# A two-layer decoder on one core: the linear-attention weight split moved between engines, and the softmax inverse spread in f16

## The diff under test

The four pieces are no longer split by GpSimd. Each is cut into four quarters of 512 columns; in tiles 2 to 9 and 11 to 18 ScalarE casts one quarter to its high part, between its copy of the gathered rows and the tanh, and VectorE subtracts it for the low part. The loads into staging stay where they are. In the cross attentions the reciprocal is scaled by 512 and split into a high and a low f16 part by two further VectorE operations, the spreading matmuls take f16 operands, two accumulated for each one before, and the scale is taken out in the multiplication that follows.

```diff
+    inv = sb("inv", [TOK, 8])
+    inv16 = [sb(f"inv16_{j}", [TOK, 2, 8], F16) for j in range(2)]
+    ident16 = sb("ident16", [TOK, TOK], F16)
...
             for c in range(4):
-                for g in range(2):
-                    ins = nc.tensor.matmul(bank[g * DH:(g + 1) * DH, 7 - parity, c * TOK:(c + 1) * TOK],
-                                           inv[:, parity, 2 * c + g:2 * c + g + 1].to_broadcast([TOK, DH]),
-                                           n.ident[0:TOK, 0:TOK], start=True, stop=True)
+                for j in range(2):
+                    for g in range(2):
+                        ins = nc.tensor.matmul(
+                            bank[g * DH:(g + 1) * DH, 7 - parity, c * TOK:(c + 1) * TOK],
+                            inv16[j][:, parity, 2 * c + g:2 * c + g + 1].to_broadcast([TOK, DH]), ident16[:],
+                            start=j == 0, stop=j == 1)
...
+        nc.vector.tensor_copy(ident16[:], n.ident[0:TOK, 0:TOK])
...
-            nc.vector.reciprocal(inv[:, parity, :], total[:, parity, :]).then_inc(S("inv"), 1)
+            nc.vector.reciprocal(inv[:], total[:, parity, :])
+            dve.drain()
+            nc.vector.tensor_scalar(inv16[0][:, parity, :], inv[:], INV_SCALE, None, ALU.mult)
+            dve.drain()
+            nc.vector.scalar_tensor_tensor(out=inv16[1][:, parity, :], in0=inv[:], scalar=INV_SCALE,
+                                           in1=inv16[0][:, parity, :], op0=ALU.mult, op1=ALU.subtract) \
+                .then_inc(S("inv"), 1)
...
-            nc.vector.tensor_tensor(normal[:], bank[:, 6 + parity, 0:4 * TOK], normal[:], ALU.mult) \
+            nc.vector.scalar_tensor_tensor(out=normal[:], in0=bank[:, 6 + parity, 0:4 * TOK],
+                                           scalar=1.0 / INV_SCALE, in1=normal[:], op0=ALU.mult, op1=ALU.mult) \
                 .then_inc(S("normal"), 1)
...
+    quarters = {2 + i + (i >= 8): divmod(i, 4) for i in range(16)}
...
             scatter(s)
-            if s in (2, 5, 13, 17):
-                j = (2, 5, 13, 17).index(s)
-                stream_split(pool, n, linear_pieces(n)[j:j + 1])
...
             if s + 2 < TILES:
                 copy_rows(s + 2)
+            if s in quarters:
+                j, part = quarters[s]
+                raw, high, _ = quarter(j, part)
+                act.wait_ge(n.landed[(first_piece + j) % 2], 16 * ((first_piece + j) // 2 + 1))
+                nc.scalar.copy(high, raw).then_inc(n.split_hi, 1)
             if s + 1 < TILES:
                 gate(s + 1)
...
             if s + 2 < TILES:
                 low_rows(s + 2)
+            if s in quarters:
+                j, part = quarters[s]
+                raw, high, low = quarter(j, part)
+                dve.wait_ge(n.split_hi, highs + 4 * j + part + 1)
+                ins = nc.vector.tensor_tensor(low, raw, high, ALU.subtract)
+                if part == 3:
+                    ins.then_inc(n.split, 1)
             if s + 1 < TILES:
                 make_hidden(s + 1)
```

More of the change, by code:

```diff
@@ L74 @@
 CROSS1_SPLIT = LINEAR_SPLIT + 5
+INV_SCALE = 512.0
 PLAN = SLOTS + TILES + 7 + 4 * NB + TILES
@@ L696, in cross_attention @@
     total = sb("total", [TOK, 2, 8])
-    inv = sb("inv", [TOK, 2, 8])
+    inv = sb("inv", [TOK, 8])
+    inv16 = [sb(f"inv16_{j}", [TOK, 2, 8], F16) for j in range(2)]
+    ident16 = sb("ident16", [TOK, TOK], F16)
     y = n.x
@@ L1253, in experts, with quarter @@
     per_wave = NB // WAVES
+    first_piece, highs = n.cut, n.lows
+    n.cut += 4
+    quarters = {2 + i + (i >= 8): divmod(i, 4) for i in range(16)}
+    def quarter(j, part):
+        _, (high, low), _, _ = linear_pieces(n)[j]
+        cols = slice(512 * part, 512 * (part + 1))
+        return n.staging[:, (first_piece + j) % 2, cols], high[:, cols], low[0][2][:, cols]
     def span(s):
```

## The program it belongs to

```python
x = _layernorm(x + _L0_attn_ref(x, ...))                 # gated recurrence and its FFN
x = _layernorm(x + _L0_xattn_ref(x, ctx_768, ...))       # cross attention, 16 heads, masked
x = _layernorm(x + _L0_ffn_ref(x, gate_w, w1, w3, w2))   # 8 experts, 2 per token
x = _layernorm(x + _L1_attn_ref(x, w_qkv, w_out, b_out)) # linear attention
x = _layernorm(x + _L1_xattn_ref(x, ctx_768, ...))       # cross attention, 8 heads
x = _layernorm(x + _L1_ffn_ref(x, ...))                  # quantised FFN

# both cross attentions
dots = jnp.einsum('bhnd,bhmd->bhnm', q, k) * scale
attn = jax.nn.softmax(dots, axis=-1)
out = jnp.einsum('bhnm,bhmd->bhnd', attn, v)

# the experts
expert_weights, expert_indices = jax.lax.top_k(scores, K)
h = jax.nn.silu(xe @ w1[e].T) * (xe @ w3[e].T)
out = h @ w2[e].T

# the linear attention, whose weights are split during the experts
q, k, v = jnp.split(x @ w_qkv, 3, axis=-1)
```

## Baseline

| what | value |
|---|---|
| median of 3 runs | 1102.68 us (1100.44 to 1104.12) |
| the profiled execution, its own time | 1104.27 us |
| its span in the trace | 1102.5 us |
| TensorE matmul busy | 884.7 us, 80% |
| VectorE busy | 621.0 us, 56% |
| ScalarE busy | 545.3 us, 49% |
| GpSimd busy | 308.1 us, 28% |
| TensorE's mean granted clock | 0.902 of full speed |

### One profiled run, no edit

How to read it: one execution, slowest core, us unless ns; L and a number is a source line. 1 busy time by engine, 2 the same in 40 slices (tenths; PEclk the granted TensorE clock), 3 DMA queues, 4 the chain that set the end, 5 groups by cost and what they waited for, 6 DMA issues and landing times. The chain is left out here.

```text
span 1102.5 us, 21049 instructions
## 1 busy us (share of the span) xinstructions
PE 884.7 (80%) x7639; PEld 635.4 (58%) x7639; DVE 621.0 (56%) x1493; ACT 545.3 (49%) x1268; POOL 308.1 (28%) x215
## 2 busy tenths in 40 slices
PE   2538967999999999962977979189996999996555
PEld 1234654676667677751645646178885676765234
DVE  5675265556654545444433434577775555555886
ACT  3645445666665656640322323244444666665576
POOL 2223555877850000001144243062000510000140
PEclk9858988999999999975988989599999999998688
DMA  4210214777850000027977981230000500000001
GB/s 164 77 38 12 102 44 147 255 271 270 291 197 0 0 0 0 1 66 278 380 262 307 406 341 49 71 123 20 0 0 0 204 2 1 0 1 1 0 1 34
DMA packets 25916, 121.78 MB, mean 110 GB/s; under 512 B 3968, under 2 KB 8272, under 8 KB 21136
## 3 DMA queue, kind: packets, MB, share of 16 engines
q1 hardware_dynamic: 23840, 115.48, 29.4%
q0 software_dynamic: 2016, 5.51, 1.4%
HBM read 98.57 MB, written 22.41 MB: 110 GB/s over the span
## 5 line engine op out<-in xcount | busy, mean ns | idle before, releaser
L943 ACT ACTIVATE c_prob<-c_prob,c_negmax 112x375 f32<-112x375 f32 x192 | 115.1, 601 | 58.4 <-DVE c_negmax L1050 39.5
L1050 DVE CUSTOM_DVE_ANT_0 c_prob<-bank,c_maskbias 112x375 f32<-112x375 f32 x128 | 65.4, 544 | 40.7 <-issue 40.7
L785 PE MATMUL bank<-ident,c_prob 112*125 112x112 f32 x576 | 84.9, 284 | 0.0
L799 PE MATMUL bank<-c_pT,c_v 125*64 125x112 f32 x1152 | 76.3, 268 | 0.5 <-issue 0.4
L785 PEld LDWEIGHTS bank<-ident,c_prob 112*125 112x125 f32 x576 | 70.3, 188 | 9.7 <-issue 0.3
L799 PEld LDWEIGHTS bank<-c_pT,c_v 125*64 125x64 f32 x1152 | 55.9, 136 | 32.2 <-issue 26.7
L1180 POOL TENSOR_TENSOR arena_a<-arena_a 128x1408 f16<-128x1408 f32 (+1 forms) x24 | 70.6, 2944 | 3.5
L973 ACT COPY c_pT<-bank 125x336 f32<-125x336 f32 x96 | 41.9, 436 | 52.0 <-PE bank L785 51.3
L774 PE MATMUL bank<-c_kT,c_qT 64*112 64x375 f16 x576 | 65.9, 334 | 1.6 <-DVE c_qT L1038 1.3
L932 ACT CAST c_kT<-bank 128x375 f16<-128x375 f32 x96 | 45.4, 472 | 43.5 <-PE bank L747 43.5
L164 PE MATMUL bank<-xT,arena_b 128*128 (+1 forms) x1152 | 64.0, 216 | 2.6 <-PEq L2171 2.1
(11 more groups left out here) (292 smaller groups left out, 1988.1 us busy)
## 6 DMA issues: line engine op xcount, KB each, us to landing
arena_a<-moe SPq DMA_DIRECT2D x11, 1408.0 KB, 9.8
m_extra<-moe SPq DMA_DIRECT2D x10, 1408.0 KB, 9.6
arena_a<-in_moe SPq DMA_DIRECT2D x16, 704.0 KB, 5.5
moe<-arena_a SPq DMA_DIRECT2D x16, 704.0 KB, 3.8
staging<-in_ctxT SPq DMA_DIRECT2D x16, 562.5 KB, 3.8
arena_a<-moe SPq DMA_DIRECT2D x11, 768.0 KB, 5.6
m_extra<-moe SPq DMA_DIRECT2D x10, 768.0 KB, 6.2
arena_a<-in_moe SPq DMA_DIRECT2D x8, 768.0 KB, 5.5
```

Source lines behind the costliest of these rows:

```text
L785: ins = nc.tensor.transpose(bank[0:CT, 4 + g, t * TOK:(t + 1) * TOK], prob[:, 2 * (s % 2) + g, t * CT:(t + 1) * CT], n.ident[0:TOK, 0:TOK])
L799: ins = nc.tensor.matmul(bank[g * DH:(g + 1) * DH, 6 + parity, s * TOK:(s + 1) * TOK], v[:, parity, t, (2 * s + g) * DH:(2 * s + g + 1) * DH],
L943: nc.scalar.activation(prob[:, slot, :], prob[:, slot, :], ACT.Exp, scale=-1.0, bias=negmax[:, slot:slot + 1], accum_out=total[:, parity, ...
L1050: nc.vector.tensor_tensor_reduce(out=prob[:, slot, :], in0=bank[0:TOK, 2 + g, 0:CTX], in1=maskbias[:], scale=-1.0, scalar=3e38, op0=ALU.ad ...
```

## On the chip

Faster: a run takes 2.8% less time than it did.

The changed kernel takes 1068.99 us (median of 4 runs, 1066.74 to 1074.41), beside 1101.56 us for the kernel before (median of 4 runs): a ratio of 0.9721, with a 95% interval of 0.9662 to 0.978. The profiled execution of it took 1074.41 us, the longest of the four, with a span of 1072.6 us, 29.9 us under the span before.

A forecast was written before the change was run, and what follows sets the result against it. TensorE was taken to set the expert loop's pace, waiting for late gathers issued by GpSimd, and to be never idle in cross-attention. Sum: 1102.7 - 26 - 5 = about 1071 us, range 1063 to 1079.

The forecast's parts named there:

- The three waits go: Expert loop: TensorE's waits for gathered rows of 7.66, 6.23 and 6.97 us vanish once splits leave GpSimd, 20.9 us.
- the slow restarts: Expert loop, after the three waits: slow restarts of about 1.4 to 1.8 us also go, making some 26 us.
- GpSimd's drain and its arithmetic together were the cause: Expert loop: GpSimd idles 8.66 us at the drain, then casts and subtracts; the next gather leaves about 15 us after the scatter.
- The quarters are hidden on ScalarE and VectorE: Expert tiles: a quarter of 0.6 us fits into ScalarE's 0.86 us and VectorE's 0.92 us of waiting.
- The f16 spread saves 0 to 10 us on TensorE: Cross-attention: 16 f16 matmuls save nothing to half of 0.87 us a unit, 0 to 10 us over 24; 5 us put in.
- take some back: Cross-attention: VectorE's two further small operations, ahead of a copy TensorE needs soon, reduce the f16 saving; no separate size.
- the first and largest term: Expert loop: taking the splits off GpSimd removes the waits for gathered rows and slow restarts, some 26 us.
- The second, 5 us: Cross-attention: spreading the inverse by f16 matmuls, less VectorE's further operations, was put in as 5 us saved.

## Looking back

### Why the prediction was right, and where a term was off

The main cause of the 32.6 us (1101.56 to 1068.99) is that GpSimd no longer stops between a scatter and the next gather. Before, at three weight splits it stood for 6.6 to 8.7 us at a drain, until 0.4 to 0.8 us after the scatter ahead of it had landed, and then computed for 6.0 us, so that gathers left 12.6 to 14.6 us late, and TensorE, which sets the pace of the expert loop, waited 20.9 us for their rows. With the splits moved alone the kernel took 1074.47 us beside 1101.36 us, 26.9 us less.

- *The three waits go, 20.9 us, and 26 us with the slow restarts.* Right. In the trace of before the three tiles took 15.87, 14.47 and 15.90 us instead of 6.40 us, 27.0 us too much; after, none did. In the changed kernel's trace the whole loop is 29.7 us shorter, but 1.2 us of that come from its first 27 matmuls (6.75 instead of 7.97 us) and 1.7 us from the last down product (2.13 instead of 3.79 us), where the granted clock was higher (0.81 instead of 0.69, and 1.00 instead of 0.55). This goes with the execution and not with the change: with the splits moved alone the two took 7.95 and 3.74 us, about as before, and the loop was 27.0 us shorter. The slow restarts were slow by the clock too: over the 3.33 us behind the first wait the granted clock was 0.58.
- *GpSimd's drain and its arithmetic together were the cause.* Right, and sharper than it was put: neither alone cost TensorE more than 3.0 us. With the arithmetic left on GpSimd and only the drains taken out the expert loop took 142.2 us, as with the work moved (142.1 us), and TensorE waited 0.2 us for gathered rows. With bare drains and no arithmetic it waited 3.0 us. The gathers can be 5.6 to 7.5 us late before TensorE notices; drain plus arithmetic made them 12.6 us late and more. So moving the work was one cure, and taking out the drains alone would have been enough for the loop.
- *The quarters are hidden on ScalarE and VectorE.* Right. They take 0.64 and 0.68 us, leave both engines 0.35 and 0.33 us of idle time ahead of the tanh and the product, and tiles still take 6.40 us, with and without a quarter.
- *The f16 spread saves 0 to 10 us on TensorE, less something for VectorE's two further operations, put in as 5 us.* The mechanism was right on TensorE and mis-sized in sum. A unit's spread went from 0.87 to 0.49 us, which is near the upper bound, and in cross attention 1, where GpSimd is idle from the first spread on, 0.37 us a unit arrived (18.91 to 18.54 us, 2.2 us between the first spread and the last). The step that fell short is that VectorE's operations "take some back": they were thought of as a longer chain of short operations. In cross attention 0 GpSimd casts and subtracts expert weights at the same time, and the scaling to f16 stood still until GpSimd's instruction ended, up to 2.96 us instead of 0.17 us. TensorE waited 5.1 us for it in the changed kernel's trace, and cross attention 0 became 3.1 us longer instead of shorter. With GpSimd's work on the expert weights left out the same scaling took 0.17 us in all sixteen units, TensorE never waited for the inverse, and the stage took 260.8 us instead of 268.3 us. Of these 7.5 us 5.1 are the waits, and 1.9 fell behind the longest wait, where TensorE was busy for 21.56 instead of 19.71 us in one unit at a granted clock of 0.92 instead of 1.00. By these stages the spread would be worth an estimated 6.6 us without the hold-up (265.2 - 260.8 and 119.9 - 117.6, with roundings). Timed alone (1099.89 beside 1102.93 us), the f16 spread was worth 2.8 us by the ratio, with an interval of 0.1 to 5.5 us; how much of it is lost differs from trace to trace (cross attention 0 took 268.3, 263.1 and 264.3 us in three traces with the f16 spread and GpSimd's work beside it, and 265.2 us in each of three with the f32 spread).

The sum of 1071 us came out because the first and largest term was read from the waits themselves: 26 us put in, 26.9 us measured alone. The second, 5 us, measured 2.8 us alone; 5 us lies within its interval, near the upper end, but the hold-up by GpSimd was not foreseen, so that this term is near is luck in part. Timed alone the two pieces add up to 29.7 us; the other 2.9 of the 32.6 us lie within the interval of the whole change (0.9662 to 0.978, which is 24 to 37 us).

On the block between the two engines the Trainium skill (SBUF — State Buffer, section "SBUF: two separate sides") states that VectorE and GpSimd share a pair of ports, which one instruction holds for its whole length while the other stands still, and names VectorE's two-port modes and operations with two SBUF inputs, the latter against a GpSimd operation that reads SBUF, among those that need it. The traces agree: the scaling ended within 0.03 us of GpSimd's instruction, and a VectorE subtraction with two SBUF inputs (128x448) took up to 2.86 us in the changed kernel and at most 0.63 us without GpSimd's work on the expert weights. In which mode the scaling ran no trace shows. The reciprocal, of one f32 input and an f32 output of the same size, took 0.19 to 0.20 us in all 24 units of the changed kernel, and in seven of them GpSimd was computing all the while.

### What to carry to other kernels

Where an engine both issues indirect DMAs and computes, look at what stands between one issue and the next: a drain behind a scatter lasted about as long as the scatter took to land here, 6 to 9 us with the DMA engines busy and 1.85 us once without, and a semaphore on the one instruction that mattered left 0.1 us between the cast and the subtraction. The lookahead hid 5.6 to 7.5 us of lateness here and passed all of the rest on, so two delays that cost TensorE 0.2 and 3.0 us by themselves cost 20.9 us together. Before a short VectorE operation is put on a path that TensorE waits for, see whether GpSimd computes at that time: the price can then be what is left of GpSimd's instruction, as for the scaling here, and not the operation's own length.

### What the runs showed of the hardware that was not expected

- A drain on GpSimd with only indirect DMAs ahead of it lasted 8.88 us, and 6.6 to 8.7 us ahead of three of the casts before. Ahead of a fourth it lasted 1.85 us. Each of these stops ended 0.4 to 1.4 us after the scatter ahead of it had landed, over landings of 2.4 to 9.1 us; the same holds in the trace with the f16 spread alone (6.80, 8.43, 5.93 and 1.85 us behind landings of 7.3, 9.0, 6.1 and 2.4 us).
- An operation of 8 columns on VectorE took 17 times its usual time, 2.96 us instead of 0.17 us, without any wait for GpSimd in the program.
- Two f16 matmuls with 64 columns of weights cost TensorE 2 x 35 ns a piece where the one f32 matmul that they replace, recorded as two, cost 2 x 58 ns.
- TensorE's granted clock over the same work differed between executions by some microseconds: the last three products of the linear attention took 3.78, 3.76 and 4.31 us in the changed kernel's trace, and 2.05, 2.04 and 2.83 us in that of before and in that of the moved splits alone, behind the same idle times (2.10, 1.48 and 1.28 us). The granted clock over them was 0.50, 0.50 and 0.64 in the one and 1.00 in the other two. That is 4.9 us, as much as the whole second term of the prediction. The first 27 matmuls of the expert loop took 6.67 to 6.85 us in three of the seven traces and 7.95 to 8.10 us in four.
